# Moving VectorE's scan of the first guess into the middle of the next tile

**Profiler page.** One profiled execution on the slowest core, in us unless ns is written; L12 is line 12 of the kernel. 1 busy time (PEld: TensorE's weight loads), 2 busy tenths in 40 slices (PEclk: granted clock), 3 DMA queues, 4 the chain that ended last, 5 costly groups with the idle time before them and its releaser, 6 DMA issues. The chain is left out here.

```text
span 2273.4 us, 45335 instructions
## 1 busy us (share of the span) xinstructions
PE 2010.8 (88%) x18247; PEld 1699.2 (75%) x18247; DVE 1258.0 (55%) x2046; ACT 1000.8 (44%) x1836; POOL 229.0 (10%) x278
## 2 busy tenths in 40 slices
PE   7698999999988999569889968888888888888887
PEld 3377888888877888457667758888888888888886
DVE  2622332233345555345454437777777777777777
ACT  1210111011134555413233237777777777777776
POOL 0005710000001111222112000000000000000000
PEclk9799999999999999879999979999999999999999
DMA  9588720011134444455546421111111111111111
GB/s 324 195 364 315 281 92 16 39 55 55 55 93 156 151 153 154 152 191 185 204 146 206 148 93 39 52 49 47 47 51 51 51 51 51 51 51 51 51 51 60
DMA packets 126731, 262.85 MB, mean 116 GB/s; under 512 B 26421, under 2 KB 59445, under 8 KB 118090
## 3 DMA queue, kind: packets, MB, share of 16 engines
q1 hardware_dynamic: 108106, 201.14, 25.5%
q0 software_dynamic: 18560, 60.83, 7.5%
HBM read 144.49 MB, written 117.44 MB: 115 GB/s over the span
## 5 line engine op out<-in xcount | busy, mean ns | idle before, releaser
L1145 PE MATMUL gate_b<-steps_b,u_hi 128*128 128x128 f16 x4608 | 286.4, 220 | 59.9 <-DVE steps_b L1416 55.4
L1145 PEld LDWEIGHTS gate_b<-steps_b,u_hi 128*128 128x128 f16 x4608 | 258.4, 98 | 87.2 <-DVE steps_b L1416 69.2
L1355 DVE TENSOR_TENSOR_SCAN h_b<-keep_b,gain_b 128x520 f32<-128x520 f32 (+1 forms) x224 | 278.2, 1242 | 16.8 <-DVE gain_b L1393 2.9
L600 DVE TENSOR_TENSOR plain<-plain,factor_s 128x512 f32<-128x512 f32 x64 | 44.0, 688 | 376.3 <-PE factor_s L527 344.2
L564 ACT ACTIVATE plain<-up_s 128x512 f32<-128x512 f32 x64 | 38.3, 599 | 454.4 <-PE up_s L527 454.4
L1145 PE MATMUL gate_b<-h_b,u_hi 128*128 128x128 f16 x3072 | 195.9, 220 | 17.8 <-DVE h_b L1355 15.7
L1145 PEld LDWEIGHTS gate_b<-h_b,u_hi 128*128 128x128 f16 x3072 | 178.4, 97 | 29.9 <-DVE h_b L1355 26.9
L1278 ACT ACTIVATE cand_b<-gate_b 128x512 f32<-128x512 f32 (+1 forms) x224 | 134.2, 599 | 135.6 <-PE gate_b L1145 135.6
L1264 ACT ACTIVATE r_b<-gate_b 128x512 f16<-128x512 f32 (+1 forms) x224 | 133.8, 597 | 78.8 <-PE gate_b L1145 76.8
L903 PE MATMUL in_bank<-in_x_hi,w_hi 128*128 128x512 f32 x384 | 160.0, 417 | 3.2 <-DVE in_x_lo L1003 3.2
L904 PE MATMUL in_bank<-in_x_lo,w_hi 128*128 128x512 f32 x384 | 157.2, 409 | 0.0
(11 more groups left out here) (224 smaller groups left out, 4385.1 us busy)
## 6 DMA issues: line engine op xcount, KB each, us to landing
share_in_b<-input_shares SPq DMA_DIRECT2D x34, 768.0 KB, 5.3
input_shares<-in_shares SPq DMA_DIRECT2D x24, 1024.0 KB, 4.0
x_sorted<-nothing_s SPq DMA_DIRECT2D x1, 18432.0 KB, 48.0
rt_x_in<-x_sorted SPq DMA_DIRECT2D x72, 256.0 KB, 2.6
routed_rows<-rt_rows POOLq DMA_DIRECT2D x72, 256.0 KB, 2.4
plain<-x_t SPq DMA_DIRECT2D x17, 1024.0 KB, 6.7
x_rows<-in_x_dram SPq DMA_DIRECT2D x10, 1024.0 KB, 8.5
x_t<-x_cols SPq DMA_DIRECT2D x8, 1024.0 KB, 10.6
```

The source lines that it names most:

```text
L1145: ins = nc.tensor.matmul(to[:, m, :], weights[:, k, m * P:(m + 1) * P], columns[:, k, :], start=False, stop=m == KD - 1 and k == KD - 1, s ...
L1355: return nc.vector.tensor_tensor_scan(flat(to), flat(keep), flat(gain), 0.0, ALU.mult, ALU.add)
```

**Old kernel.**

| what | number |
|---|---|
| TensorE busy, share of the span | 88% |
| VectorE busy, share of the span | 55% |
| starts of the 8 scans (L1047), us | 1032.59, 1075.36, 1116.99, 1158.64, 1206.60, 1249.39, 1291.03, 1324.62 |
| start of `mix` of tile 1, after 10.34 us of idle that a gather ended | 995.59 us |
| start of L1052 (VectorE, rests of U, once, behind the fourth scan) | 1163.00 us |
| ScalarE's three L964 ahead of it | 1157.10 to 1162.60 us |
| start of `mix` of tile 5 behind L1052 | 1169.59 us |
| spacing of the matmuls within a block, in steady work | 0.23 us |
| granted clock, 1076:1081, 1081:1086, 1086:1091, 1091:1096 | 1.00, 0.87, 0.79, 1.00 |
| gather of 128 rows, from issue to landing, median, in 1066:1165 | 4.0 us and 4.2 us; at most 5.9 us |
| store of one gate of a tile, issue to landing, median | 4.1 us |
| DMA in 1066:1165 | 187 GB/s |

**Reference program.**

```python
x = x + mixture_of_experts(x, cond)          # shared expert + top 2 of 8 routed ones, over 3
xz = x @ W_z;  xr = x @ W_r;  xh = x @ W      # "input shares" of the gates, all times at once
...
def step(h, xs):                              # 2048 steps, one after the other
    z = sigmoid(xzt + h @ U_z + vz)
    r = sigmoid(xrt + h @ U_r + vr)
    hh = tanh(xht + r * h @ U + vh)
    return (1.0 - z) * h + z * hh
```

**Change tried.**

`mix`, the evictions and the making of `x1` stay where they are. The gate product, the carried first column and the scan of tile i - 1 move into a function `guess_states`, which VectorE runs in tile i behind the eviction of block 3; the last tile's follows the loop. SyncE's store of the guess moves with it, behind the store of the first gate of the next tile.

```diff
             def _(sp):
+                def store_guess(i):
+                    sp.wait_ge(guessed, i + 1)
+                    for q in range(PER_TILE):
+                        sp.dma_start(g.guess[i, q], guess[:, :, q * CH:(q + 1) * CH]).then_inc(guess_stored, 16)
...
                         sp.dma_start(g.shares[i].rearrange("q p c k t -> c p q k t")[c], shares[:, :, c]
                                      ).then_inc(stored, 16)
-                    sp.wait_ge(guessed, i + 1)
-                    for q in range(PER_TILE):
-                        sp.dma_start(g.guess[i, q], guess[:, :, q * CH:(q + 1) * CH]).then_inc(guess_stored, 16)
+                        if c == 0 and i >= 1:
+                            store_guess(i - 1)
+                store_guess(TILES - 1)
...
+                def guess_states(i):
+                    dve.wait_ge(gates_done, 3 * (i + 1))
+                    nc.vector.tensor_tensor(timed(gain0), z0[:], timed(gain0), ALU.mult).then_inc(gain_done, 1)
...
+                    nc.vector.tensor_tensor_scan(flat(guess), flat(keep0), flat(gain0), 0.0, ALU.mult, ALU.add
+                                                 ).then_inc(guessed, 1)
...
                             if n == 9:
                                 split(i + 1)
-                    dve.wait_ge(gates_done, 3 * (i + 1))
-                    nc.vector.tensor_tensor(timed(gain0), z0[:], timed(gain0), ALU.mult).then_inc(gain_done, 1)
...
-                    nc.vector.tensor_tensor_scan(flat(guess), flat(keep0), flat(gain0), 0.0, ALU.mult, ALU.add
-                                                 ).then_inc(guessed, 1)
+                        if n == 3 and i >= 1:
+                            guess_states(i - 1)
...
+                guess_states(TILES - 1)
```

More of the change, by code:

```diff
@@ L1005, in split @@
                     ins.then_inc(x_split, 1)
+                def guess_states(i):
+                    dve.wait_ge(gates_done, 3 * (i + 1))
+                    nc.vector.tensor_tensor(timed(gain0), z0[:], timed(gain0), ALU.mult).then_inc(gain_done, 1)
+                    if i % (TILES // B) == 0:
+                        nc.vector.memset(gain0[:, :, 0:1], 0.0).then_inc(begun, 1)
+                    else:
+                        nc.vector.tensor_copy(gain0[:, :, 0:1], guess[:, :, TILE:TILE + 1]).then_inc(begun, 1)
+                    dve.wait_ge(gain_done, i + 1)
+                    dve.wait_ge(begun, i + 1)
+                    if i >= 1:
+                        dve.wait_ge(guess_stored, 16 * PER_TILE * i)
+                    flat = lambda t: t[:].rearrange("p k t -> p (k t)")
+                    nc.vector.tensor_tensor_scan(flat(guess), flat(keep0), flat(gain0), 0.0, ALU.mult, ALU.add
+                                                 ).then_inc(guessed, 1)
                 split_w(0)
```

**Predicted.** TensorE sets the pace, waiting in seven tiles for VectorE's mix; after the change the gathers bound the mix. The sum 2276.7 - 38 + 2 gave near 2241 us, range 2236 to 2252 us.

**After the run.** New time over old: 0.9833, so faster.

The kernel after takes 2236.23 us (median of 4 runs, 2234.57 to 2241.74) against 2275.49 us of the kernel before on the same chip. The ratio is 0.9833, with a 95% interval of 0.9811 to 0.9854: 1.7% faster, or 38 to 39 us. The profiled execution of after was the longest of the four, 2241.74 us, with a span of 2240.0 us.

What follows compares the result with a forecast made beforehand.

Steps and rivals of the forecast that it cites:

- The 0.79: Behind TensorE's gap in an ordinary tile: granted clock read in 1086:1091, costing another 1.5 to 3 us.
- a good microsecond: Ordinary tile: gathers land at about 1115.3, the 4.3 us mix ends near 1119.7, that far before TensorE asks.
- the allowance of 2 us for late gathers: Term added to the forecast time: late gathers may leave a few tenths a tile, about 2 us.
- 2276.7 - 38: Forecast sum before the 2 us: 34 us from tiles 1, 2, 3, 5 and 6, and 4 from tile 4.
- its way to a slower kernel: Earlier stores and base load delay gathers and mix, late eviction stops TensorE in seven tiles: 2285 us; slower, chance 0.02.
- the 1.2 us: In the slower case, TensorE's stop for the late eviction in each of seven tiles.

**Why the prediction was right.**

**What bounds the stage.** The prediction said that TensorE sets the pace of the stage of the shares and stops in seven tiles for VectorE's mix, because VectorE runs tile i's scan ahead of the mix for tile i + 1. That held, and it is the main cause of the measured 38 us: in the kernel before, the wait, product and scan of tile i held back the mix that TensorE needs next for 7.8 us, and the change took them away. With the scan moved directly behind the mix, and not to the middle of the tile, the kernel took 2239.4 us; with the scan in its old place and only SyncE's store of the guess moved it took 2274.5 us, against 2275.5 to 2275.9 us before (two sets of runs). In the five ordinary tiles the waits of 4.5 us went to none. VectorE cannot bring the ready mix forward by itself: in the trace before, the mix starts right when the scan ends (1121.35 us), though its rows had arrived: the last gather was issued at 1111.05 us, and none there took more than 5.9 us. The Trainium skill, "TensorE: Matmul & The Clock Gate", in the table at its head, calls VectorE's queue a strict FIFO; the trace agrees.

**The gap and the clock.** It priced an ordinary tile at 4.55 us of gap and 1.5 to 3 us of lowered clock, and expected 35.3 us for each tile afterwards. The tiles took 35.32 us, from 41.6 and 42.7 us. The clock's part was 1.75 to 2.9 us a tile and 11.0 us in all, 29% of the gain. The 0.79 that the prediction read for the clock is a mean over 5 us; stretches of 2 us show 0.50, 0.72 and 1.00 there. With no gaps the granted clock stayed at 1.00 over three tiles.

**Tile by tile.** It expected 7.5, 6.3, 6.3, 7.5 and 6.3 us from tiles 1, 2, 3, 5 and 6; they gave 7.4, 6.3, 6.3, 7.4 and 6.3. Tile 4 was to gain 4 us, since there the rests of U (what f16 leaves of the three recurrent matrices, made once) stand ahead of the mix, and gained 3.9: these rests now wait 3.84 us for ScalarE to make their inputs and then run for 6.6 us, and TensorE still waits 7.22 us. Tile 0's wait for a gather stayed, 8.2 us before and 8.3 us after.

**The gathers.** It said that the gathers would set the start of the mix next and that this would still be in time by a good microsecond. The mix does wait for them now, 1.1 to 2.3 us in a tile; in four of the five tiles it ended 1.9 to 2.1 us before TensorE asked, in the tightest 0.8 us. The step that missed is small: the allowance of 2 us for late gathers. None of it was spent, since no ordinary tile shows an idle bracket. The sum without it is 2276.7 - 38, and the tiles measured 37.6 us.

**The middle of the tile.** It said that the scan would delay block 5's eviction by 0.5 us, unnoticed. The delay was 0.4 us (6.42 us from block 3's eviction to block 5's, 6.04 us before), and TensorE had no gap. With the scan directly behind the mix, block 1's eviction came 6.5 us later than in the kernel after. The stage was 0.75 us longer then, of which 0.69 us stand in tile 4, behind a gap that both kernels have.

**What it did not price.** Its sum has no term for SyncE's part, the later store of the guess; that part came up only in its way to a slower kernel, where the transfers that it lets go earlier delay the gathers. By itself it brings nothing that can be seen (2274.5 us, ratio 0.9981 to 1.0), but without it the moved scan makes the kernel slower: 2313.3 us. SyncE would then wait for the scan ahead of the load of `base`, which lands in the middle of the tile, and TensorE stops for 10.4 us in each of six tiles. The prediction's way to a slower kernel, late gathers and a late eviction that stops TensorE for 1.2 us a tile, was not this one and did not occur; no row gave the 1.2 us, and an eviction that came 0.4 us late left no idle bracket.

**What stays open.** The measured median, 2236.23 us, is just inside the range of 2236 to 2252 us, and one of its four runs lies below it. The predicted 2241 us lies 5 us above the median, 2 us of it from the allowance and 1 us from the median of before, which was 2275.49 us in these runs; the rest is within the spread of single runs, which the stages ahead show as well (3 us either way at the end of tile 0). In two of the six profiles, that of the kernel after among them, 2 us of it come from eight matmuls of the routing that take longer, with the granted clock at 1.00 in both; why is open. The variants with the scan behind the mix and with the product ahead of it have medians about 3 us above that of the kernel after, while the stage is only 0.75 us longer in each; these differences are smaller than the runs resolve.

**What to carry to other kernels.**

Look at what stands in an engine's program order ahead of the one result that the bounding engine waits for, and move behind it whatever has a later reader; of two places behind it, 0 and some 5 us later, both gave the same time here. Before moving it, follow its signal into every other queue: a DMA queue that waits for the moved work in its old place holds up all transfers issued behind that wait, and can turn the gain into a loss of the same size. Price a gap of TensorE with its idle time and with the slower clock behind it; the latter was 1.5 to 2.9 us here for 4.5 us of idle.

**What the runs showed of the hardware.**

The same idle time does not always cost the same. Gaps of 4.49 to 4.55 us lowered the granted clock to 0.50, but in two tiles the clock came back late enough to cost 2.9 us, and in three it cost 1.75 to 1.8 us. Neither the tile nor the length of the gap settles this: with the store of the guess moved alone, the gaps of 4.5 us cost 1.5 to 1.8 us in all five tiles, while tile 4's gap of 11.16 us cost 2.9 us, where one of 11.15 us cost 1.6 us in the kernel before. What does settle it is open. A gap of about 0.1 us, as in the run with the product ahead of the mix, left the clock at 1.00. The Trainium skill, "TensorE: Matmul & The Clock Gate", Part 1, tells of the two levels, 1.2 and 2.4 GHz, which the rows at 0.50 and 1.00 agree with.

With tiles shortened from 41.6 to 35.3 us the DMA traffic rose from 188 to 224 GB/s over three tiles, and the gathers' median time to landing only from 4.0 and 4.2 us to 4.5 and 4.3 us.

A scan over 2056 columns in f16 takes 4.44 us on VectorE, 2.16 ns a column, and an f32 subtraction of 2048 columns 2.3 us, 1.1 ns a column. The Trainium skill, "DVE: opcode table, instruction layouts, handler registers and perf-mode slots", section 6, has the built-in scan at half throughput; against the f32 subtraction the two durations agree with that. For a scan f16 is no faster than f32: over 520 columns, in the recurrence, both take 1.24 us. For the product of two f16 tensors it is: 2048 columns take 1.23 us, 0.60 ns a column.
